# Soft mixture of experts on eight half-height tiles, with a combine stage of two batches at once

## The chip, the cores and the metric

The kernel runs on one core of one Trainium2 chip. The metric is the device time of one launch in microseconds (us). A time beside a kernel is the median of several timed runs; every row of a trace belongs to one profiled execution, with its own time. Of the engines, PE is TensorE's matrix multiply and PEld its load of stationary weights, DVE is VectorE, ACT is ScalarE, POOL is GpSimd, and SP is SyncE, which here issues DMAs only.

## The reference

One transformer layer over 16 batches, each of 16 image tokens and 512 text tokens of width 192: embeddings, an attention with 64 landmarks and 12 heads, and a soft mixture of 64 experts, both with a residual. The change touches the last part, in which x is the normalised token array of a batch, D = 192, n = 64 experts and H = 768:

```python
logits = jnp.einsum('bmd,dnp->bmnp', xn, phin)
d = jax.nn.softmax(logits, axis=1)                     # dispatch, over tokens
c = jax.nn.softmax(logits.reshape(b_, m_, n_ * p_), axis=-1)   # combine, over experts
xs = jnp.einsum('bmd,bmnp->bnpd', xn, d)
h = jax.nn.gelu(jnp.einsum('bnpd,ndh->bnph', xs, w1) + b1[None, :, None, :], approximate=False)
ys = jnp.einsum('bnph,nhd->bnpd', h, w2) + b2[None, :, None, :]
y = jnp.einsum('bnpd,bmnp->bmd', ys, c)
...
h = h + _L0_ffn_ref(_layernorm(h, axis=-1), ...)
```

All data is float32. The two weight arrays of the experts are 64 x 192 x 768 and 64 x 768 x 192 numbers, 75.5 MB together, and each is read once.

## The kernel before

The program has six stages, one after another: setup, landmarks, pseudo-inverse, attention (with the router of the mixture in it), experts, combine. The token array `h` stays on the core from the first stage to the last.

**Attention and router.** A loop takes a batch per turn; the router of batch b runs one turn behind the attention of batch b + 1. On DVE a turn ends with `tail3` (the two softmaxes' shifts; ACT then takes the exponentials, `eD` for the dispatch and `eC` for the combine weights), `norms` (an inverse square root in integer and float steps for the next layer norm), `tail4` (the sums of `eC` over the experts and their reciprocals, kept in `rsum` for the last stage) and `tail5` (copies of the transposed combine weights to `CT`, which go to memory as `router_rows`). PE's own `tail5` transposes the experts' inputs `xs` and then `eC` (lines 1509 to 1514); it waits for `eC_in`, the exponentials. PE takes its instructions in the order of the code, and so does every other engine.

**Experts.** The loop at line 1860 runs 8 turns of two groups, u = 0 and u = 1, of four experts each. Weights of a group lie in `w1[u]` and `w2[u]`, 2304 KB each, loaded by SP's queue (`load_experts`): the load of the next turn into `w1[u]` waits until `layer1` of that u is done (`first[u]`), the one into `w2[u]` until `layer2` is done (`second[u]`). SP issues in the order w1[0], w2[0], stores of group 0, w1[1], w2[1], stores of group 1. `layer1` multiplies the 16 inputs of each expert (padded to 32) by its weights and adds the bias through a fourth product with a row-picking matrix. The four experts of a group are four tiles of the array, 64 rows by 32 columns: the expert j takes row half j % 2 and column quarter j. So of the eight such tiles of the array four are at work, with moving widths of 512 and 256. ACT then takes the gelu, PE transposes the hidden values in six blocks, DVE copies them (`hT`), `layer2` multiplies them on four tiles of 128 x 32, and DVE copies the result (`ys`), which four stores of 16 x 192 take to `expert_rows`. In a turn PE does layer1(0), layer1(1), layer2(0), layer2(1).

**Combine.** After the last store the results are loaded back (`Y`, line 1990), the bias `b2` too, and the combine weights `CT` of a batch at a time. DVE adds `b2` to `Y`'s rows of a batch; PE multiplies `CT` (64 rows by 128 columns stationary) by them, five products a batch (four tiles of 128 tokens and one of 16); DVE scales each by `rsum` and adds it to `h` (line 2045); POOL issues the stores of the output, two a batch. Matmuls in float32 leave two records each in the trace.

## Time and profile before

| what | value |
| --- | --- |
| median of 3 runs | 1685.03 us (1681.7 to 1687.27) |
| profiled execution | 1686.15 us, of which the span from first to last instruction is 1684.5 us |
| mean granted TensorE clock | 0.884 of full speed |
| busy share of the span | PE 81%, DVE 61%, ACT 43%, POOL 28% |
| experts stage | 1391.95 to 1608.50 us of the span |
| combine stage | 1612.00 to 1684.40 us of the span |

The profiled execution lies 1.1 us above the median of the runs, and 1.65 us of its time lie outside the span.

### The profile page before, as it was taken

The numbers are of one execution on the slowest core, as the hardware profiler recorded it, in microseconds if no ns is written. First come the engines' busy times: TensorE is split into PE (matmuls) and PEld (weight loads), VectorE is DVE, ScalarE is ACT, GpSimd is POOL, SyncE is SP. The second block draws the span as 40 slices with busy tenths as digits, with TensorE's granted clock in tenths as the row PEclk, the third lists the DMA queues.
The fourth block names the chain that finished last, engine by engine and source line by source line (L and its number), as shares of the span: only waits on it lengthen the run. The fifth ranks groups of instructions, "written<-read, shape, count | busy, mean of one in ns | idle before, by whom it ended". The sixth has DMA issues, their size and how long they took to land. (4 is left out here: it accounts for less than half of the span.)

```text
span 1684.5 us, 37466 instructions
## 1 busy us (share of the span) xinstructions
PE 1366.5 (81%) x13448; PEld 930.1 (55%) x13448; DVE 1033.7 (61%) x2866; ACT 723.5 (43%) x1518; POOL 471.9 (28%) x561
## 2 busy tenths in 40 slices
PE   5037988899888998899987988989889867767668
PEld 3025666666666666899974544545545432323245
DVE  4846888878888864666655776767767740101034
ACT  2124666556656644444534455554554531101100
POOL 3366566656665600222001110100111000000013
PEclk9558999989999979999988999999999978989865
DMA  5012122222222200000003000000100008898833
GB/s 105 21 45 76 55 78 72 64 61 68 74 70 63 70 20 23 17 22 22 23 15 143 17 29 19 29 19 16 29 19 16 16 7 355 320 372 331 328 94 135
DMA packets 45271, 141.35 MB, mean 84 GB/s; under 512 B 9013, under 2 KB 20890, under 8 KB 40986
## 3 DMA queue, kind: packets, MB, share of 16 engines
q1 hardware_dynamic: 29426, 108.29, 17.6%
q0 software_dynamic: 14592, 31.67, 6.9%
q8 instruction: 62, 1.02, 0.2%
q10 hardware_dynamic: 1176, 0.25, 0.1%
q14 instruction: 15, 0.12, 0.0%
HBM read 118.89 MB, written 21.28 MB: 83 GB/s over the span
## 5 line engine op out<-in xcount | busy, mean ns | idle before, releaser
L690 PE MATMUL psum<-lm_k,lm_ql 128*128 128x64 f32 (+1 forms) x384 | 122.2, 449 | 12.4 <-ACT lm_p L875 12.2
L669 PE MATMUL psum<-lm_hnT,late_room 96*128 96x288 f32 (+1 forms) x384 | 116.7, 453 | 13.9 <-ACT lm_hnT L794 13.9
L1922 PE MATMUL psum<-ex_w,ex_xg 64*32 64x512 f32 (+1 forms) x768 | 87.8, 597 | 46.6 <-DMA ex_w<-in_L_ffn_w 41.6
L1961 DVE COPY ex_hT<-psum 128x768 f32<-128x768 f32 x16 | 15.3, 958 | 162.5 <-PE psum L1932 162.5
L690 PEld LDWEIGHTS psum<-lm_k,lm_ql 128*128 128x128 f32 x384 | 68.3, 200 | 67.5 <-issue 54.7
L1700 DVE TENSOR_REDUCE at_neg<-psum 128x12 f32<-128x768 f32 (+1 forms) x80 | 76.0, 951 | 39.1 <-PE psum L1414 33.9
L875 ACT ACTIVATE lm_p<-psum,lm_small 128x576 f32<-128x576 f32 x96 | 70.4, 734 | 67.0 <-DVE lm_small L992 67.0
L669 PEld LDWEIGHTS psum<-lm_hnT,late_room 96*128 96x128 f32 x384 | 77.5, 212 | 35.1 <-ACT lm_hnT L794 17.6
L1954 ACT ACTIVATE ex_hs<-psum 128x768 f32<-128x768 f32 x16 | 13.0, 811 | 185.8 <-PE psum L1922 185.8
L1589 ACT ACTIVATE at_e<-at_e 128x768 f32<-128x768 f32 (+1 forms) x80 | 67.0, 837 | 58.5 <-DVE at_e L1701 57.4
L1413 PE MATMUL psum<-at_kl,at_qb 128*128 128x512 f32 (+1 forms) x160 | 84.9, 612 | 6.2 <-DMA at_qb<-q_rows 5.0
L1423 PE MATMUL psum<-const,at_e 128*128 128x128 f32 x480 | 69.2, 281 | 23.0 <-ACT at_p1T L1584 19.2
L1193 PE MATMUL psum<-pi_r,pi_q 64*64 64x80 f32 (+1 forms) x2304 | 83.9, 226 | 4.7 <-DVE pi_r L1245 4.6
L1584 ACT ACTIVATE at_p1T<-psum 128x256 f32<-128x256 f32 (+3 forms) x160 | 60.2, 427 | 58.4 <-PE psum L1423 58.1
L1212 ACT ACTIVATE pi_q<-psum 128x480 f32<-128x480 f32 x96 | 54.7, 570 | 68.0 <-PE psum L1186 68.0
L1193 PEld LDWEIGHTS psum<-pi_r,pi_q 64*64 64x64 f32 x2304 | 80.0, 133 | 6.6 <-DVE pi_r L1245 6.6
L1922 PEld LDWEIGHTS psum<-ex_w,ex_xg 64*32 64x32 f32 x768 | 25.0, 120 | 100.3 <-issue 48.9
L996 DVE COPY lm_p3T<-psum 128x512 f32<-128x512 f32 x96 | 65.9, 686 | 23.2 <-PE psum L707 23.2
L992 DVE TENSOR_REDUCE lm_small<-psum 128x1 f32<-128x576 f32 x96 | 71.0, 751 | 12.7 <-PE psum L690 12.7
L1701 DVE TENSOR_TENSOR at_e<-psum,at_neg 128x768 f32<-128x768 f32 (+1 forms) x80 | 76.4, 955 | 2.8
L1380 POOL COPY h<-at_hw 128x768 f32 (+1 forms) x16 | 13.2, 826 | 220.9 <-DVE at_hw L1730 220.9
L1423 PEld LDWEIGHTS psum<-const,at_e 128*128 128x128 f32 x480 | 53.8, 142 | 38.5 <-ACT at_p1T L1584 25.9
(289 smaller groups left out, 3382.9 us busy)
## 6 DMA issues: line engine op xcount, KB each, us to landing
ex_w<-in_L_ffn_w SPq DMA_DIRECT2D x32, 2304.0 KB, 12.6
q_rows<-lm_q SPq DMA_DIRECT2D x16, 528.0 KB
at_qb<-q_rows SPq DMA_DIRECT2D x16, 528.0 KB, 3.5
out<-h POOLq DMA_DIRECT2D x16, 384.0 KB, 2.9
attn_rows<-lm_x SPq DMA_DIRECT2D x16, 192.0 KB
pi_x_in<-attn_rows SPq DMA_DIRECT2D x16, 192.0 KB, 2.7
router_rows<-at_CT SPq DMA_DIRECT2D x16, 132.0 KB, 2.3
co_CT<-router_rows SPq DMA_DIRECT2D x16, 132.0 KB, 2.5
```

Of the source, the lines that this page charges most:

```text
L669: last = nc.tensor.matmul(ps[:, bank(product), 0:width], c.wT[:, e, lo:lo + P], hnT[:, e, c0:c0 + width], start=(e == 0), stop=(e == 1))
L690: last = nc.tensor.matmul(ps[:, bank(f"sim3_{p}") + c0 // 512, 0:n], ql[:, 2 * p:2 * p + 2, :], src[:, c0:c0 + n], start=True, stop=True)
L875: nc.scalar.activation(p3[:, p % 3, :], src, ACT.Exp, bias=small[:, 3, p:p + 1], accum_out=small[:, 4, p:p + 1]).then_inc(exp3, 1)
L992: nc.vector.tensor_reduce(small[:, 3, p:p + 1], src, AX.X, ALU.max, negate=True).then_inc(max3, 1)
L996: nc.vector.tensor_copy(p3T[:, 0:TT, p, :], ps[:, bank(f"p3T_{p}"), :].rearrange("p (k m) -> p k m", m=HW)).then_inc(S.free(f"p3T_{p}"), 1)
L1193: last = nc.tensor.matmul(bb[s][at, p, lo:EV], q[at, s, p, 0:M], r[at, s, p, lo:EV], start=True, stop=True)
L1413: nc.tensor.matmul(out[0:n, 0:512], qb[:, 0, c0:c0 + n], klf[:, 0:512], start=True, stop=True)
L1423: last = nc.tensor.transpose(out[:, P * p:P * p + P], e1[:, k, HW * p:HW * p + HW], c.ident)
L1589: nc.scalar.activation(e1[0:n, k, :], e1[0:n, k, :], ACT.Exp).then_inc(exp_in, 1)
L1700: ch.link(nc.vector.tensor_reduce(neg[0:n, k % 2, :], src, AX.X, ALU.max, negate=True))
L1701: nc.vector.tensor_tensor(e1[0:n, k, :].rearrange("p (h m) -> p h m", m=M), src, neg[0:n, k % 2, :].unsqueeze(2).to_broadcast([n, NH, M]), ...
L1922: last = nc.tensor.matmul(hid[u][R32 * j:R32 * j + R32, c0:c0 + n], x, w, start=(k == 0), stop=(k == 3))
```

## The change

The change has three parts.

First, in the router the combine weights are divided by their sum at once. `tail4` on DVE moves ahead of most of `norms` (whose first steps become `norms_begin`), multiplies `eC` by the reciprocals in two more instructions and signals `eC_scaled`; PE's `tail5` waits for this in place of `eC_in`. The buffer `rsum` and its clearing are gone.

Second, in the experts stage each expert's hidden width is split into two parts of 384. Row half q takes all the rows of its own experts, and the column quarter g = 2a + part holds both row halves: the eight tiles of 64 x 32 are all used, the two row halves of one column quarter writing to different banks of PSUM. The moving weights of a part are three numbers out of every six. The order on PE becomes layer1(0), layer2(0), layer1(1), layer2(1). A group's results go out in one store of 128 x 192 in place of four. When SP has issued all the weights it also loads the combine weights of 14 of the 16 batches, `b2` twice, and the results of the first 56 experts; then come the last two stores, and after them the results of the last 8 experts, half from SP's queue and half from ACT's.

Third, the combine stage takes two batches at once, batch 2i in the lower and 2i + 1 in the upper half of the rows, in banks of their own. DVE adds `b2` to all results in two instructions and then does 20 units of one addition each (16 of 128 x 2 x 384, 4 for the image tokens), without a scale. The stage is unrolled. The stores of the output are issued by SP (16) and ACT (16, and 4 for the image tokens), none by POOL.

The core of the diff:

```diff
-            nc.gpsimd.memset(c.rsum[:], 1.0).then_inc(room_cleared, 1)
...
-                te.wait_ge(eC_in, b + 1)
+                te.wait_ge(eC_scaled, b + 1)
...
-            def norms(b):
+            def norms_begin(b):
 
                 ch.link(nc.vector.tensor_scalar(t1[:], mv[:, :, 1], 1e-24, 1e-29, ALU.mult, ALU.add))
                 ch.link(nc.vector.scalar_tensor_tensor(v192[:], mv[:, :, 1], float(H), t1[:], ALU.mult, ALU.max))
-                rsqrt(nc, ch, rn[:], t1[:], v192[:])
+                for j in range(2):
+                    rsqrt_step(nc, ch, rn[:], t1[:], v192[:], j)
+
+            def norms(b):
+
+                for j in range(2, RSQRT_STEPS):
+                    rsqrt_step(nc, ch, rn[:], t1[:], v192[:], j)
+                ch.wait()
                 nc.vector.scalar_tensor_tensor(shift[:], mv[:, :, 0], -1.0, rn[:], ALU.mult, ALU.mult).then_inc(normed, 1)
...
-                at = c.rsum[:, bass.ds(b, 1), :].rearrange("p b k -> p (b k)")
-                ch(nc.vector.reciprocal(at[:, 0:TT], sumC[:, 0:TT]))
-                ch(nc.vector.reciprocal(at[0:NI, TT:TILES], sumC[0:NI, TT:TILES]))
+                ch(nc.vector.reciprocal(negC[:, 0:TT], sumC[:, 0:TT]))
+                ch.link(nc.vector.reciprocal(negC[0:NI, TT:TILES], sumC[0:NI, TT:TILES]))
+                nc.vector.tensor_tensor(eC[:, 0:TT, :], eC[:, 0:TT, :], negC[:, 0:TT].unsqueeze(2).to_broadcast([P, TT, NE]), ALU.mult)
+                nc.vector.tensor_tensor(eC[0:NI, TT:TILES, :], eC[0:NI, TT:TILES, :],
+                                        negC[0:NI, TT:TILES].unsqueeze(2).to_broadcast([NI, 1, NE]), ALU.mult).then_inc(eC_scaled, 1)
...
                     tail3(i - 1)
                 if tail:
+                    norms_begin(i)
+                if router:
+                    tail4(i - 1)
+                if tail:
                     norms(i)
                 if router:
-                    tail4(i - 1)
...
-    hid = [ps[:, 2 * u:2 * u + 2, :].rearrange("p k n -> p (k n)") for u in range(2)]
+    half = F // 2
+    hid = [ps[:, 2 * u:2 * u + 2, 0:half] for u in range(2)]
...
+    def results(queue, q, n0, n1):
+
+        queue.dma_start(c.Y[M * q + n0:M * q + n1], c.y_dram[n0:n1, q:B:2, :]).then_inc(c.y_in, 16)
...
-                for j in range(G):
-                    sp.dma_start(c.y_dram[bass.ds(i * (2 * G) + (G * u + j), 1)].rearrange("n b d -> (n b) d"),
-                                 ys[R32 * j:R32 * j + B, u, :]).then_inc(ys_out[u], 16)
+                sp.dma_start(c.y_dram[bass.ds(i * (2 * G) + G * u, G)].rearrange("n b d -> (n b) d"), ys[:, u, :]
+                             ).then_inc(ys_out[u], 16)
...
+            for i in range(B // 2 - 1):
+                sp.dma_start(c.CT[i], c.c_dram[2 * i:2 * i + 2].rearrange("b n t -> (b n) t")).then_inc(c.ct_in, 16)
+            for q in range(2):
+                sp.dma_start(c.b2[M * q:M * q + M], t["L0_ffn_b2"]).then_inc(c.b2_in, 16)
+            for u in range(2):
+                sp.wait_ge(ys_out[u], DMA + 16 * (turns - 1))
+            for q in range(2):
+                results(sp, q, 0, NE - 2 * G)
             for u in range(2):
                 store(turns - 1, u)
             for u in range(2):
-                sp.wait_ge(ys_out[u], DMA + 16 * G * turns)
+                sp.wait_ge(ys_out[u], DMA + 16 * turns)
+            results(sp, 0, NE - 2 * G, NE)
...
-                for c0, n in ((0, 512), (512, F - 512)):
-                    for k in range(4):
-                        for j in range(G):
-                            rows, a = slice(M * (j % 2), M * (j % 2) + M), j // 2
-                            x = xg[rows, u, k, a, :] if k < 3 else pick[rows, u, a, :]
-                            w = w1[u][rows, a, F * k + c0:F * k + c0 + n] if k < 3 else c.b1[rows, c0:c0 + n]
-                            last = nc.tensor.matmul(hid[u][R32 * j:R32 * j + R32, c0:c0 + n], x, w, start=(k == 0), stop=(k == 3))
+                for k in range(4):
+                    for a in range(G // 2):
+                        for part in range(2):
+                            for q in range(2):
+                                rows, g = slice(M * q, M * q + M), 2 * a + part
+                                x = xg[rows, u, k, a, :] if k < 3 else pick[rows, u, a, :]
+                                w = w1[u][rows, a, F * k:F * k + F] if k < 3 else c.b1[rows, :]
+                                w = w.rearrange("p (n s c) -> p s n c", s=2, c=3)[:, part]
+                                out = hid[u][R32 * g:R32 * g + R32, q, :].rearrange("p (n c) -> p n c", c=3)
+                                last = nc.tensor.matmul(out, x, w, start=(k == 0), stop=(k == 3))
                 last.then_inc(first[u], 1)
...
-                    last = nc.tensor.transpose(flip[:, P * f:P * f + P], hs[:, u, f:F:FC], c.ident)
+                    at = half * (f // 3) + f % 3
+                    last = nc.tensor.transpose(flip[:, P * f:P * f + P], hs[:, u, at:half * (f // 3) + half:3], c.ident)
...
-                        last = nc.tensor.matmul(ps[R32 * j:R32 * j + R32, 6 + u, 0:H], hT[:, u, f, R32 * j:R32 * j + R32],
-                                                w2[u][:, j, f, :], start=(f == 0), stop=(f == FC - 1))
+                        g = 2 * (j // 2) + f // 3
+                        last = nc.tensor.matmul(ps[R32 * j:R32 * j + R32, 6 + u, 0:H],
+                                                hT[:, u, 3 * (j % 2) + f % 3, R32 * g:R32 * g + R32], w2[u][:, j, f, :],
+                                                start=(f == 0), stop=(f == FC - 1))
...
-                layer1(i, 0)
-                layer1(i, 1)
-                layer2(i, 0)
-                layer2(i, 1)
+                for u in range(2):
+                    layer1(i, u)
+                    layer2(i, u)
...
+            for u in range(2):
+                sc.wait_ge(ys_out[u], DMA + 16 * turns)
+            results(sc, 1, NE - 2 * G, NE)
...
+            sp.dma_start(c.CT[turns - 1], c.c_dram[B - 2:B].rearrange("b n t -> (b n) t")).then_inc(last_ct, 16)
+            for i in range(turns):
+                sp.wait_ge(added, tile_unit(i, 0) + 1)
+                for q in range(2):
+                    dst = t["out"][2 * i + q, NI:NI + 2 * P, :].rearrange("(k p) h -> p k h", p=P)
+                    sp.dma_start(dst, c.h[:, TT * (2 * i + q):TT * (2 * i + q) + 2, :]).then_inc(tiles_stored, 16)
+            sp.wait_ge(tiles_stored, 16 * B)
...
+            def claim(n):
+                if n >= 4:
+                    te.wait_ge(added, n - 3)
+
+            def tiles(i, part):
+                n = tile_unit(i, part)
+                claim(n)
+                for k in range(2):
+                    c0 = NI + P * (2 * part + k)
+                    for q in range(2):
+                        rows = slice(M * q, M * q + M)
+                        last = nc.tensor.matmul(banks(n)[:, q, H * k:H * k + H], c.CT[i][rows, c0:c0 + P], Y[rows, i, :],
+                                                start=True, stop=True)
+                last.then_inc(full, 1)
...
+            te.wait_ge(c.ct_in, 16 * (turns - 1))
+            te.wait_ge(last_ct, 16)
+            for i in range(turns):
+                te.wait_ge(y_full, 1 if i == 0 else 2)
+                tiles(i, 0)
+                tiles(i, 1)
+                if i % 2:
+                    images(i // 2)
...
+            def rows(i0, i1):
+
+                nc.vector.tensor_tensor(Y[:, i0:i1, :], Y[:, i0:i1, :], c.b2.unsqueeze(1).to_broadcast([P, i1 - i0, H]), ALU.add
+                                        ).then_inc(y_full, 1)
+
+            def tiles(i, part):
+                n = tile_unit(i, part)
+                ve.wait_ge(full, n + 1)
+                h = c.h[:, 2 * TT * i:2 * TT * i + 2 * TT, :].rearrange("p (q k) h -> p q (k h)", q=2)[:, :, W * part:W * part + W]
+                nc.vector.tensor_tensor(h, banks(n), h, ALU.add).then_inc(added, 1)
...
+            ve.wait_ge(c.y_in, 64)
+            ve.wait_ge(c.b2_in, 32)
+            rows(0, 1)
+            rows(1, turns)
```

Where instructions move, the order on three engines is the following. On DVE, a turn of the attention loop before, from the last steps of `norms` (lines 150 to 156 are its square-root steps) to the reciprocals of `tail4`:

```order
L154 SCALAR_TENSOR_TENSOR at_t<-at_t,at_v 128x5
L72 REGISTER_ALU
L156 SCALAR_TENSOR_TENSOR at_rn<-at_t,at_rn 128x5
L72 REGISTER_ALU
L1758 SCALAR_TENSOR_TENSOR at_shift<-at_mv,at_rn 128x5
L1780 TENSOR_REDUCE at_sumC<-at_eC 128x4
L1781 TENSOR_REDUCE at_sumC<-at_eC 16x1
L72 REGISTER_ALU
L1783 ISA
L1783 RECIPROCAL rsum<-at_sumC 128x4
L1784 ISA
L1784 RECIPROCAL rsum<-at_sumC 16x1
```

And after, from the last step of `norms_begin` on:

```order
L150 TENSOR_SCALAR at_rn<-at_t 128x5
L1792 TENSOR_REDUCE at_sumC<-at_eC 128x4
L1793 TENSOR_REDUCE at_sumC<-at_eC 16x1
L72 REGISTER_ALU
L1794 RECIPROCAL at_negC<-at_sumC 128x4
L1795 RECIPROCAL at_negC<-at_sumC 16x1
L72 REGISTER_ALU
L1796 TENSOR_TENSOR at_eC<-at_eC,at_negC 128x256
L1797 TENSOR_TENSOR at_eC<-at_eC,at_negC 16x64
L152 TENSOR_TENSOR at_t<-at_rn 128x5
L72 REGISTER_ALU
L154 SCALAR_TENSOR_TENSOR at_t<-at_t,at_v 128x5
```

The sums and reciprocals stood behind all steps of the root; now they and the two multiplications stand behind its first steps, and the rest follows.

On PE, one turn of the experts' loop before (`ex_w_0` and `ex_w_1` are the weights of u = 0 and u = 1, L1922 is layer1, L1932 the transposes and L1939 layer2):

```order
L1922 MATMUL psum<-ex_w_0,ex_xg 32x512 x12
L1922 MATMUL psum<-ex_b,ex_pick 32x512 x4
L1922 MATMUL psum<-ex_w_0,ex_xg 32x256 x12
L1922 MATMUL psum<-ex_b,ex_pick 32x256 x4
L1922 MATMUL psum<-ex_w_1,ex_xg 32x512 x12
L1922 MATMUL psum<-ex_b,ex_pick 32x512 x4
L1922 MATMUL psum<-ex_w_1,ex_xg 32x256 x12
L1922 MATMUL psum<-ex_b,ex_pick 32x256 x4
L1932 MATMUL psum<-const,ex_hs 128x128 x6
L1939 MATMUL psum<-ex_w_0,ex_hT 32x192 x24
L1932 MATMUL psum<-const,ex_hs 128x128 x6
L1939 MATMUL psum<-ex_w_1,ex_hT 32x192 x24
```

And after, where L1954 is layer1, L1965 the transposes and L1973 layer2:

```order
L1954 MATMUL psum<-ex_w_0,ex_xg 32x384 x24
L1954 MATMUL psum<-ex_b,ex_pick 32x384 x8
L1965 MATMUL psum<-const,ex_hs 128x128 x6
L1973 MATMUL psum<-ex_w_0,ex_hT 32x192 x24
L1954 MATMUL psum<-ex_w_1,ex_xg 32x384 x24
L1954 MATMUL psum<-ex_b,ex_pick 32x384 x8
L1965 MATMUL psum<-const,ex_hs 128x128 x6
L1973 MATMUL psum<-ex_w_1,ex_hT 32x192 x24
```

layer1 of group 1 stood between layer1 and the transposes of group 0; now each group is finished before the next begins, and layer1 has one width.

On SP's queue, the end of the experts' stage and the start of the last before, from the end of the loop:

```order
L1888 REGISTER_ALU
L1888 COMPARE_AND_BRANCH
L1885 DMA expert_rows<-ex_ys 16x192 x8
L1878 UNCONDITIONAL_BRANCH
L1987 UNCONDITIONAL_BRANCH
L1990 DMA co_Y<-expert_rows 64x3072
L1991 DMA co_b<-in_L_ffn_b 64x192
L1992 UNCONDITIONAL_BRANCH
```

And after, from the end of the loop to the output's first stores:

```order
L1908 REGISTER_ALU
L1908 COMPARE_AND_BRANCH
L1913 DMA late_room<-router_rows 128x528 x4
L1913 DMA landk<-router_rows 128x528 x3
L1915 DMA late_room<-in_L_ffn_b 64x192 x2
L1897 DMA V<-expert_rows 56x8x192 x2
L1905 DMA expert_rows<-ex_ys 128x192 x2
L1897 DMA V<-expert_rows 8x8x192
L1899 UNCONDITIONAL_BRANCH
L2023 UNCONDITIONAL_BRANCH
L2025 DMA late_room<-router_rows 128x528
L2030 DMA out<-h 128x2x192 x16
```

The combine weights, the bias and most of the results stood behind the last store and a barrier; now they stand ahead of it, behind the last weights.

## Rows read from the trace of the kernel before

**Rows 1.** Windows: three stages; busy us (xcount) by engine, granted clock, DMA share, GB/s.

```profile
core 0: us, PE busy (x) PEld busy (x) DVE busy (x) ACT busy (x) POOL busy (x), PEclk, DMA share, GB/s
958.70:1358.10 399.40, 352.48 (x2071) 205.00 (x2070) 279.38 (x807) 208.36 (x442) 45.43 (x74) 0.94 0.07 21
1391.95:1608.50 216.55, 156.74 (x1888) 71.28 (x1888) 21.03 (x32) 22.66 (x24) 7.08 (x32) 0.87 0.83 331
1612.00:1684.40 72.40, 57.66 (x160) 40.62 (x160) 33.62 (x96) 0.00 (x0) 21.13 (x32) 0.50 0.39 131
```

**Rows 2.** Timeline, experts: start, us, engine, line, what [idle before <- releaser].

```profile
1391.95 0.41 SPq L1854 DMA_DIRECT2D ex_w<-in_L_ffn_w  x1
...
1435.20 1.08 PE L1932 MATMUL psum<-const,ex_hs 128*128 128x128 f32 x6
1435.35 0.81 ACT L1954 ACTIVATE ex_hs<-psum 128x768 f32<-128x768 f32 x1 [13.42 <-PE psum L1922]
...
1437.33 2.16 PE L1939 MATMUL psum<-ex_w,ex_hT 128*32 128x192 f32 x48 [1.05 <-DVE ex_hT L1961]
...
1439.55 0.41 SPq L1857 DMA_DIRECT2D ex_w<-in_L_ffn_w  x1
...
1443.63 2.78 PE L1922 MATMUL psum<-ex_w,ex_xg 64*32 64x512 f32 x24
...
1448.39 0.61 PE L1922 MATMUL psum<-ex_b,ex_pick 64*32 64x256 f32 x8
...
1454.65 5.34 PE L1922 MATMUL psum<-ex_w,ex_xg 64*32 64x512 f32 x24 [5.65 <-DMA ex_w<-in_L_ffn_w]
```

**Rows 3.** Windows of the experts' stage, columns as in rows 1.

```profile
1449.50:1463.50 14.00, 8.85 (x70) 3.08 (x70) 0.00 (x0) 1.02 (x2) 0.58 (x3) 0.76 1.02 418
1400.00:1430.00 30.00, 21.25 (x276) 9.80 (x272) 2.63 (x4) 3.71 (x4) 1.33 (x6) 0.94 0.95 381
```

**Rows 4.** DMA issues: queue, xcount, KB each, median us from issue to landing.

```profile
ex_w<-in_L_ffn_w SPq DMA_DIRECT2D x32, 2304.0 KB, 12.6
...
co_Y<-expert_rows SPq DMA_DIRECT2D x1, 768.0 KB, 6.5
```

**Rows 5.** Timeline, from the last experts to the first product of combine.

```profile
1608.15 0.36 DVE L1964 COPY ex_ys<-psum 128x192 f32<-128x192 f32 x1 [2.28 <-PE psum L1939]
1612.00 0.54 SPq L1990 DMA_DIRECT2D co_Y<-expert_rows  x1
...
1619.83 57.66 PE L2022 MATMUL psum<-co_yb,co_CT 64*128 64x192 f32 x160 [11.74 <-DMA co_CT<-router_rows]
```

**Rows 6.** Groups by line and form, attention, DVE: busy us, mean ns | idle before.

```profile
L1701 DVE TENSOR_TENSOR at_e<-psum,at_neg 128x768 f32<-128x768 f32 x52 | 49.8, 957 | 1.8
```

**Rows 7.** Timeline, the end of combine.

```profile
1677.53 0.40 DVE L2045 SCALAR_TENSOR_TENSOR h_img<-psum,rsum,h_img 16x192 f32<-16x192 f32 x1
1678.35 0.79 POOL L2004 DMA_DIRECT2D out<-h  x1 [2.28 <-DVE h_img L2045]
1679.13 0.52 POOL L2006 DMA_DIRECT2D out<-h_img  x1
```

**Rows 8.** Timeline, router's end in one turn of attention, DVE and PE.

```profile
1219.57 0.42 DVE L1774 TENSOR_TENSOR at_eC<-at_rt,at_negC 128x256 f32<-128x256 f32 x1
1219.92 0.21 DVE L1775 TENSOR_TENSOR at_eC<-at_rt,at_negC 16x64 f32<-16x64 f32 x1
...
1220.65 0.17 DVE L150 TENSOR_SCALAR at_rn<-at_t 128x5 int32<-128x5 int32 x1
...
1221.61 0.87 PE L1511 MATMUL psum<-const,at_xs 128*128 128x128 f32 x3 [1.41 <-ACT at_xs L1584]
...
1222.73 0.41 DVE L1780 TENSOR_REDUCE at_sumC<-at_eC 128x4 f32<-128x256 f32 x1
...
1223.54 0.15 DVE L1784 RECIPROCAL rsum<-at_sumC 16x1 f32 x1
```

**Rows 9.** Timeline, pseudo-inverse, PE: products on 64 x 64 tiles.

```profile
700.21 1.05 PE L1193 MATMUL psum<-pi_r,pi_q 64*64 64x80 f32 x24 [0.58 <-DVE pi_r L1245]
```

**Rows 10.** Groups by line and form, weight loads of PE: busy us, mean ns.

```profile
L1423 PEld LDWEIGHTS psum<-const,at_e 128*128 128x128 f32 x402 | 44.4, 140 | 29.7 <-ACT at_p1T L1584 25.2 <-issue 3.9
...
L1932 PEld LDWEIGHTS psum<-const,ex_hs 128*128 128x128 f32 x96 | 14.2, 234 | 5.7 <-issue 5.7
```

127 lines of the change are left out of this document (53 added, 74 removed).

## The prediction

> **What bounds the kernel now.** I read the windows of the three stages first [rows 1]. In the 399.4 us of attention PE is busy for 352, at a clock of 0.94. In the experts' 216.55 us PE is busy for 157 and the 16 DMA engines for 0.83 of the time at 331 GB/s. In combine's 72.4 us the clock is 0.50 all through, and PE is busy for 58 and DVE for 34.
>
> Then the timeline of the experts [rows 2]. layer2(0) starts at 1437.33, and at its end, 1439.55, SP issues the next w2[0]. At 1454.65 layer1(1) starts, when w1[1], issued just behind, has landed: PE stood idle for 5.65 us, and works slowly (24 records in 5.34 us, where those at 1443.63 took 2.78). It is a ring: w2[0] can be loaded only after layer2(0), which stands in PE's order behind layer1(1), which waits for w1[1], which stands in SP's queue behind w2[0]. Meanwhile the DMA engines run dry in each turn: when full they move 418 GB/s [rows 3], so that a load of 2304 KB (2.36 MB) takes 5.64 us, two 11.3; from 1439.55 to 1454.65 there are 15.1, of which 3.8 are the first transfer's start and the last one's landing. Neither PE nor the DMA engines bound this stage, but the order of the two. That a load takes 12.6 us from issue to landing [rows 4] says that they queue behind one another.
>
> Behind it stands a handoff in series [rows 5]: the last copy at 1608.15, the results loaded from 1612.00 on, the first product at 1619.83. Then PE at half clock paces combine.
>
> **Experts, part by part.** layer1 takes 1443.63 to 1449.00 at full clock, 5.4 us, with four tiles at once [rows 2]. A tile now takes four products of 512 columns and four of 256, 3072 columns; on eight tiles it takes four of 384, 1536: half, 2.7 us. Whole chain of a group: layer1 2.7, gelu 0.81 and hops between engines, 0.3 by estimate, transposes to the end of layer2 4.3 (1435.20 to 1439.49), together 8.1. The two loads of a group take 11.3, so the chain is shorter. In the new order of PE, w2[0] is asked for without a wait for w1[1], which is then already in the queue; at any time two or more loads stand in it. So I let the stream run without a gap from the first issue at 1391.95: 30 loads (the first two landed earlier) by 5.64 are 169.3, 13 stores of 98 KB 3.1, start and landing 3.8: the last weights land at 1568.2. Behind them in the queue come 1.89 MB of combine weights, 4.5 us at 418 GB/s and 15 at the 121 GB/s of the `co_Y` load (768 KB in 6.5 us) [rows 4]; I take 5, since their pieces are 2 KB long. The bias adds 0.3. The results of 56 experts, 0.69 MB, cost 1.6 at 418 and 5.7 at 121 GB/s; their pieces are those of `co_Y`, but its 6.5 holds a start and a landing: 3.7. The last stores 0.5. This makes 1577.7. layer2 of the last group, 1.8 us after 1568.2 at full clock and 4.0 at half, is covered by these transfers; without them it would stand on the path. From there to the first product: the results of 8 experts go through a landing again, 3.5 at least (as the stores from 1608.51 to 1612.00) and 7.8 at most (1612.00 to 1619.83) [rows 5], 4.4 taken, nearer to the small transfer. First product at 1582 in place of 1619.83: **-37.8**.
>
> The shorter waits also change the clock. Here the sum needs nothing of it: with layer1 at half clock (5.4, as at 1454.65) the chain is 10.8, still under 11.3; with all of it at half clock (the 4.3 hold 3.2 of matrix work and become 7.5) it is 14, over it. PE would be busy for 2.7 + 1.08 + 2.16 = 5.9 of 11.3 us, 53%, where now 157 of 216.55, 72%, go with a clock of 0.87 [rows 1], so the clock is the open part of it.
>
> **Combine.** 20 units on DVE, each an addition of 128 x 768 numbers out of PSUM, which took 0.957 us in attention [rows 6]: 1.0 with a hop, 20 us. PE has four products a unit. Now 80 products (160 records) take 57.66 us [rows 1], 0.72 each with their waits; layer1's first three products of 512 columns a tile, 5.34 us at half clock [rows 2], make 0.67 for 192 columns. Two row halves at once give 1.33 a unit at half clock and 0.67 at full. In the experts the clock stands at 0.87 over the stage in spite of the idle stretch in each turn, so it comes back each time; in combine, whose products fill half the rows of the array, it stays at 0.50 [rows 1]. The new ones fill all rows, so I take the experts' case: four units at 1.33, the rest at 1.0, and 1.3 for the first unit's products: 22.6, between 20.4 (DVE alone) and 28 (half clock to the end). Now it is 58.1, from 1619.83 to the last addition's end at 1677.93 [rows 7]: **-35.5**. The output is 6.3 MB, 15 us at 418 GB/s, issued along the way; it stays hidden. The last store is issued straight behind the last addition in place of two issues of POOL, 0.79 and 0.52: **-1**.
>
> **Attention.** `tail4` on DVE can start after L150, when ACT's exponentials are there, at 1220.85 [rows 8]. Sums and reciprocals took 0.96 (1222.73 to 1223.69), the two multiplications have the shapes of L1774 and L1775, 0.42 and 0.21, less overlap: 1.55, so `eC_scaled` comes at 1222.4. PE's transposes began at 1221.61 and would have to wait 0.84 us more, a hop of 0.05 with it, since `xs` stands behind the same wait. Behind PE queue the transposes of `eC` and the next batch's products. In 15 turns that is 12.6. A turn has other waits of PE (352 busy of 399.4 us leave 3.6 in each of the 13 turns of 30.7 [rows 1]), which a delay may shorten: bounds 0 and 12.6; no row decides, I take the middle, **+6**. The later rest of `norms` ends about 1.9 us later, with ACT's next normalisation behind it; this lies mostly in the same delay.
>
> **Sum.** -37.8 - 35.5 - 1 + 6 = -68.3; span 1684.5 to 1616.2, with the 1.65 outside it 1617.9 beside the profiled 1686.15; on the median's scale, 1.1 lower, **1617**.
>
> **Rivals.**
>
> *Row halves take turns.* The trace shows tiles of 64 x 64 at once, 24 records of 80 columns in 1.05 us [rows 9], but not two row halves that write the same 32 or 128 columns. If they share a port to PSUM, layer1 stays at 5.4 (chain 10.8) and combine costs 2.67 a unit at half clock, 54.6 with its start in place of 22.6: **1649**. For it: nothing but the missing row.
>
> *The stage keeps its pace.* If PE, or its clock, or a wait I have not seen leaves a group at 13.5 us (216.55 / 16), the last copy stays at 1608.5; then stores 3.5 and 4.4 make the first product 1616.4 in place of 1582: +34, **1651**. Against it: the ring is opened. For it: the clock.
>
> *The stream is slower when it doesn't pause.* The 30 us from 1400 ran at 381 GB/s [rows 3]: 72.1 MB (30 loads and 13 stores) take 189 in place of 172.4, +17, **1634**.
>
> The Trainium skill, "DMA: Bandwidth & Descriptors", section "Where 436 GB/s comes from", says that for transfers between HBM and the core's memory the HBM side binds, at about 358 GB/s: by it the stream is an estimated 201 us, +29, 1646. The 418 GB/s over 14 us speak against it here, so of this rival's chance I leave it 0.01.
>
> *Slower than before: the strided weights.* layer1's moving operand takes three of six numbers. No row shows such a moving operand; for stationary ones the strided L1932 takes 234 ns a load and the contiguous L1423 140 [rows 10], 1.7 times. At 1.7 layer1 is 4.5 and the chain 9.9, hidden under 11.3. The chain decides from 11.3 us on; the whole gain is gone when a group takes 4.3 us more (68 over 16), 15.6, layer1 10.2, 3.8 times. With 4 times (10.8) a group takes 16.2, 78 us more in all, and the time is **1695**.
>
> On this the Trainium skill, "SBUF — State Buffer", section "Door 1: The DMA port swizzle", speaks of lines of 16 bytes that want two accesses each for full rate. Runs of 12 bytes in 24 have two on average; by it I would expect a size nearer 1 than 4.
>
> *The change does nothing:* only if loads, combine and clock all stayed; 1 in 100.
>
> **How the numbers follow.** Forecast 0.75, with its own range 1606 (combine 20.4, attention 0, results and combine weights at 418 GB/s) to 1634 (attention 12.6, combine 28, results at 121 GB/s, 7.8 to the first product); slower stream 0.06; row halves in turns 0.08; same pace 0.07; strided 0.03; nothing 0.01. From 1604 to 1650 takes in all but the same pace, the strided case, no change and some of the forecast's ends, together under 0.2. About 0.3% (5 us) is what a measurement can tell from no change: faster 0.96, same 0.01, slower 0.03.
>
> **What would show it.** In the trace after: DMA share near 1.0 and above 400 GB/s from 1392 to 1568; no idle of PE behind `ex_w` before layer1 of u = 1 with an empty queue; layer1 of 64 records in about 2.7 us at full clock; combine's first product near 1582 and a DVE unit each 1.0 us; a wait of `xs`'s transposes on DVE. It is wrong if the clock of the experts' stage falls so far that a chain passes 11.3 us, if layer1 takes over 5 us at full clock, if combine's clock stays at 0.50 with 1.33 a unit, or if attention grows by more than 13 us.

## The result, and the profile after

The changed kernel takes 1626.07 us (median of 4 runs, 1612.79 to 1627.06) beside 1684.31 for the kernel before in the same comparison: a ratio of 0.9635, 95% interval 0.9583 to 0.9688. A second comparison gave 1632.78 (6 runs, 1621.4 to 1635.27) and a ratio of 0.9669 (0.9643 to 0.9695). The forecast was 1617 with a range of 1604 to 1650. Runs of the changed kernel lie up to 14 us apart, and no profile shows what set the 1612.79 apart.

The profiled execution has a span of 1624.9 us, 59.6 less than before. I cut both spans at the same three events: the first issue of an expert's weights (in the attention stage), the third (the first one of the experts' stage), and combine's first product.

| stretch | before | after | difference | forecast |
| --- | --- | --- | --- | --- |
| start to first weight issue | 884.9 | 884.2 | -0.7 | 0 |
| attention, to the third weight issue | 507.0 | 528.4 | +21.4 | +6 |
| experts and handoff, to combine's first product | 227.9 | 188.7 | -39.1 | -37.8 |
| combine to the end of the span | 64.7 | 23.6 | -41.1 | -36.5 |

So three terms came out near their forecast, and the one called open at both ends, attention, cost three and a half times as much. These are the windows of the changed kernel, with the columns of [rows 1]: eleven turns of attention, the experts' stage up to the end of the weight stream, and combine:

```profile
969.29:1322.94 353.65, 306.92 (x1749) 173.83 (x1749) 241.16 (x705) 177.33 (x376) 40.55 (x66) 0.92 0.07 21
1412.59:1588.10 175.51, 113.76 (x1836) 56.74 (x1837) 19.73 (x30) 22.65 (x24) 7.08 (x32) 0.91 1.01 418
1601.00:1624.80 23.80, 17.84 (x160) 14.10 (x160) 19.20 (x21) 0.00 (x0) 0.00 (x0) 0.86 0.82 273
```

The DMA engines are full for 175 us at 418 GB/s, where they had moved 331 over the whole stage. The timeline of a group in the experts' stage answers to [rows 2] (L1954 is layer1, L1965 the transposes, L1973 layer2):

```profile
1450.76 3.65 PE L1973 MATMUL psum<-ex_w,ex_hT 128*32 128x192 f32 x48 [1.05 <-DVE ex_hT L1998]
...
1455.73 2.64 PE L1954 MATMUL psum<-ex_w,ex_xg 64*32 64x384 f32 x48 [1.32 <-DMA ex_w<-in_L_ffn_w]
1458.16 1.01 PE L1954 MATMUL psum<-ex_b,ex_pick 64*32 64x384 f32 x16
1459.30 0.81 ACT L1988 ACTIVATE ex_hs<-psum 128x768 f32<-128x768 f32 x1 [9.30 <-PE psum L1954]
...
1460.16 0.96 PE L1965 MATMUL psum<-const,ex_hs 128*128 128x128 f32 x6 [0.99 <-ACT ex_hs L1988]
...
1462.17 2.16 PE L1973 MATMUL psum<-ex_w,ex_hT 128*32 128x192 f32 x48 [1.05 <-DVE ex_hT L1998]
```

PE still waits for weights ahead of each layer1 (1.32 us here), but as the follower of a stream that never stops. The clock falls now and then: the layer2 at 1450.76, granted 0.50 for most of its time, took 3.65 us, the one at 1462.17, at full clock, took 2.16. layer1 takes 3.44 us at full clock (1455.73 to 1459.17), not 2.7.

The handoff answers to [rows 5]:

```profile
1582.25 3.37 PE L1954 MATMUL psum<-ex_w,ex_xg 64*32 64x384 f32 x48 [2.78 <-DMA ex_w<-in_L_ffn_w]
...
1588.14 0.88 SPq L1897 DMA_DIRECT2D V<-expert_rows  x2
...
1589.84 3.60 PE L1973 MATMUL psum<-ex_w,ex_hT 128*32 128x192 f32 x48 [1.05 <-DVE ex_hT L1998]
1593.49 0.36 DVE L2001 COPY ex_ys<-psum 128x192 f32<-128x192 f32 x1 [3.71 <-PE psum L1973]
1597.68 0.31 SPq L1897 DMA_DIRECT2D V<-expert_rows  x1
...
1600.63 1.83 DVE L2085 TENSOR_TENSOR V<-V,late_room 128x192 f32<-128x192 f32 x2 [6.79 <-DMA V<-expert_rows]
1601.33 5.49 PE L2046 MATMUL psum<-V,late_room 64*128 64x192 f32 x32 [7.89 <-DMA late_room<-router_rows]
```

The results of the first 56 experts are asked for at 1588.14, while PE has the last group before it. From the last copy's end at 1593.85 the store takes until 1597.68 and the last load until 1600.63. And combine:

```profile
1603.02 0.96 DVE L2092 TENSOR_TENSOR h<-psum,h 128x768 f32<-128x768 f32 x1 [0.56 <-PE psum L2046]
...
1604.30 0.96 DVE L2092 TENSOR_TENSOR h<-psum,h 128x768 f32<-128x768 f32 x1 [0.32 <-PE psum L2046]
...
1613.15 3.53 DVE L2092 TENSOR_TENSOR h<-psum,h 128x768 f32<-128x768 f32 x4
...
1620.93 0.94 DVE L2098 TENSOR_TENSOR h_img<-psum,h_img 16x768 f32<-16x768 f32 x1
1622.03 0.52 ACTq L2078 DMA_DIRECT2D out<-h_img  x1
```

The first units wait for PE, 1.28 us apart (0.96 and 0.32); later ones follow one another on DVE, 0.88 us each. First product to last addition: 20.5 us. The clock stands at the lower of its two levels (0.50 of full speed) for about the first 6 us, and at the upper one behind:

```profile
1601.33:1607.78 6.45, 6.45 (x40) 5.41 (x40) 4.92 (x5) 0.00 (x0) 0.00 (x0) 0.53 0.41 135
1607.78:1619.20 11.42, 11.30 (x122) 8.66 (x120) 11.29 (x15) 0.00 (x0) 0.00 (x0) 1.00 1.02 340
```

From the last addition to the end of the span there are 3.0 us, where there were 6.6 [rows 7].

**Where attention lost 21 us.** The groups of PE over eleven turns (968.96 to 1306.87 before, 969.29 to 1322.94 after) tell it, since hardly any group but the following has another busy or idle time than before. Before (busy us, mean ns | idle before):

```profile
L1438 PE MATMUL psum<-at_p1T,at_zb 128*32 128x512 f32 x132 | 29.3, 806 | 0.0
L1438 PE MATMUL psum<-at_p1T,const 128*32 128x512 f32 x132 | 22.6, 592 | 0.0
L1511 PE MATMUL psum<-const,at_xs 128*128 128x128 f32 x33 | 9.6, 429 | 15.3 <-ACT at_xs L1584 15.3
```

After, the same three:

```profile
L1443 PE MATMUL psum<-at_p1T,at_zb 128*32 128x512 f32 x132 | 33.9, 918 | 0.0
L1443 PE MATMUL psum<-at_p1T,const 128*32 128x512 f32 x132 | 28.6, 781 | 0.0
L1516 PE MATMUL psum<-const,at_xs 128*128 128x128 f32 x33 | 8.2, 376 | 22.7 <-DVE at_eC L1797 22.7
```

The wait ahead of `xs`'s transposes grew from 15.3 to 22.7 us, 0.67 a turn, and DVE's multiplication ends it now. Behind the transposes stand the products of L1443 (L1438 before), attention's output, and they became slower by 10.6 us (51.9 to 62.5), while the transposes themselves became 1.4 shorter. 7.4 + 10.6 - 1.4 = 16.6, against 15.7 for the eleven turns as a whole (337.9 to 353.7; records overlap a little). The mean clock fell from 0.94 to 0.92. A turn of the kernel before, and the first two turns of the changed one, show that this mean hides two kinds of turn:

```profile
968.96:999.68 30.72, 27.13 (x159) 15.73 (x159) 21.50 (x63) 16.03 (x36) 3.69 (x6) 0.94 0.07 22
969.29:1002.07 32.78, 28.54 (x159) 15.96 (x159) 21.92 (x65) 16.14 (x36) 3.69 (x6) 0.90 0.07 21
1002.07:1033.65 31.58, 27.33 (x159) 15.62 (x159) 21.92 (x65) 16.13 (x36) 3.69 (x6) 0.95 0.07 21
```

Read in windows of half a microsecond, each of the eleven turns of before has one stretch at the lower clock, all equally long. In the changed kernel six turns (31.4 to 31.7 us each) have a stretch of that length, and five (32.8 to 33.0 us) one of twice the length. Together they are 37.5 us at the lower clock before and 54.6 after. The 17.1 us more, at half speed, are worth 8.5, and with the 7.4 of waits make 15.9, where the eleven turns grew by 15.7.

### The profile page after: what moved, and what is told of

Read it like the earlier page. It is cut to its first block and busy times, and to the rows that moved or that the text cites. A ratio compares the mean times of both kernels' runs of the same rounds, so it can differ in the third digit from the quotient of the medians.

```text
span 1624.9 us, 36871 instructions
## 1 busy us (share of the span) xinstructions
PE 1296.5 (80%) x13448; PEld 890.3 (55%) x13448; DVE 1025.7 (63%) x2824; ACT 725.2 (45%) x1518; POOL 452.2 (28%) x528
## 5 line engine op out<-in xcount | busy, mean ns | idle before, releaser
L674 PE MATMUL psum<-lm_hnT,late_room 96*128 96x288 f32 (+1 forms) x384 | 116.7, 453 | 13.9 <-ACT lm_hnT L799 13.9
L1998 DVE COPY ex_hT<-psum 128x768 f32<-128x768 f32 x16 | 15.3, 958 | 121.2 <-PE psum L1965 121.2
L1428 PE MATMUL psum<-const,at_e 128*128 128x128 f32 x480 | 68.7, 280 | 23.0 <-ACT at_p1T L1589 19.2
L1954 PE MATMUL psum<-ex_w,ex_xg 64*32 64x384 f32 x768 | 49.1, 647 | 34.3 <-DMA ex_w<-in_L_ffn_w 29.3
L1428 PEld LDWEIGHTS psum<-const,at_e 128*128 128x128 f32 x480 | 53.6, 141 | 38.2 <-ACT at_p1T L1589 25.9
L1191 PE MATMUL psum<-pi_ev 64*64 64x80 f32 x1920 | 69.7, 229 | 0.0
```

The source lines that it names most:

```text
L674: last = nc.tensor.matmul(ps[:, bank(product), 0:width], c.wT[:, e, lo:lo + P], hnT[:, e, c0:c0 + width], start=(e == 0), stop=(e == 1))
L1191: last = nc.tensor.matmul(a[s][at, p, :], x[at, s, p, 0:M], x[at, s, p, :], start=True, stop=True)
L1428: last = nc.tensor.transpose(out[:, P * p:P * p + P], e1[:, k, HW * p:HW * p + HW], c.ident)
```

## The experiments

The stretches are those of the table above, read from the timeline of one profiled execution of each kernel. no_norm and dve_only leave the division of the combine weights out of the result.

| kernel | median us (range) | ratio to before, 95% | attention | experts and handoff | combine |
| --- | --- | --- | --- | --- | --- |
| changed, again | 1632.78 (1621.4 to 1635.27) | 0.9669 (0.9643 to 0.9695) | 528.5 | 188.7 | 23.6 |
| no_norm | 1606.26 (1601.19 to 1612.7) | 0.9517 (0.9493 to 0.954) | 508.5 | 188.0 | 22.5 |
| dve_only | 1601.75 (1599.9 to 1610.36) | 0.95 (0.9475 to 0.9526) | 508.1 | 188.6 | 22.6 |
| split | 1615.5 (1604.02 to 1620.03) | 0.9557 (0.9525 to 0.9588) | 518.1 | 188.2 | 22.6 |
| old_order | 1634.1 (1632.45 to 1637.42) | 0.9696 (0.9674 to 0.9718) | 527.8 | 200.0 | 23.3 |
| four_tiles | 1622.38 (1619.32 to 1629.86) | 0.9631 (0.9596 to 0.9665) | 527.6 | 188.9 | 23.5 |
| contiguous | 1633.33 (1629.18 to 1638.03) | 0.9683 (0.9659 to 0.9706) | 528.5 | 190.9 | 22.9 |
| no_preload | 1631.55 (1623.26 to 1635.81) | 0.967 (0.9633 to 0.9707) | 527.7 | 192.4 | 23.4 |
| early | 1595.52 (1592.82 to 1599.66) | 0.947 (0.945 to 0.949) | 502.5 | 188.9 | 23.0 |
| early_split | 1589.86 (1580.92 to 1602.54) | 0.9441 (0.9403 to 0.9479) | 497.4 | 188.7 | 23.0 |
| order_alone | 1652.26 (1651.33 to 1656.13) | 0.9816 (0.9793 to 0.9839) | 507.6 | 193.1 | 64.6 |

The totals of one kernel spread by 5 to 22 us. The stretches are steadier (attention 528.4 and 528.5 in two profiles of the changed kernel, and the experts' stretch 188.0 to 188.9 in the seven profiles whose experts' stage is that of the changed kernel) and carry the verdicts on single stages; the first weight issue lies between 877 and 894 us in these profiles, whatever the edit.

### What attention's price is made of

For comparison, the changed kernel itself:

> The changed kernel as it is, for comparison with the variants beside it: 1626 us, with a spread of 1613 to 1627 as measured so far. If the attention stage's price hangs on where the stretch of low clock falls in a turn, its fast executions (near 1613) should show a turn near 31.5 us and its slow ones near 32.2.

Its median came out 6 us above the first one. The thought that faster executions have shorter turns was not borne out: the profiled one, 1621.4 us, has 528.5 in attention as the one of 1627.06 had 528.4, and differs from it ahead of that.

**no_norm.**

```diff
-                te.wait_ge(eC_scaled, b + 1)
+                te.wait_ge(eC_in, b + 1)
...
                 if tail:
                     norms_begin(i)
+                    norms(i)
                 if router:
                     tail4(i - 1)
-                if tail:
-                    norms(i)
-                if router:
                     tail5(i - 1)
```

(and the two multiplications left out)

> Router as before the change: tail4 behind norms again, no multiplication of the combine weights, and TensorE's transposes wait for the exponentials alone. The division of the combine weights by their sum is left out. Whatever the mechanism, this gives the whole price of the attention part: its turn should go back from 32.15 to 30.7 us, 21 us less over 15 turns, so about 1605 us.

Attention went back to 508.5 us: the part costs 20 us there, and 26.5 in the medians (1632.78 to 1606.26).

**dve_only.** The multiplications write `aside`, and PE waits for `eC_in`; VectorE's order is the changed one.

```diff
-                te.wait_ge(eC_scaled, b + 1)
+                te.wait_ge(eC_in, b + 1)
...
-                nc.vector.tensor_tensor(eC[:, 0:TT, :], eC[:, 0:TT, :], negC[:, 0:TT].unsqueeze(2).to_broadcast([P, TT, NE]), ALU.mult)
-                nc.vector.tensor_tensor(eC[0:NI, TT:TILES, :], eC[0:NI, TT:TILES, :],
+                nc.vector.tensor_tensor(aside[:, 0:TT, :], eC[:, 0:TT, :], negC[:, 0:TT].unsqueeze(2).to_broadcast([P, TT, NE]), ALU.mult)
+                nc.vector.tensor_tensor(aside[0:NI, TT:TILES, :], eC[0:NI, TT:TILES, :],
...
```

> VectorE's order and work as in the changed kernel, but the two multiplications write into a buffer that nothing reads, and TensorE's transposes wait for the exponentials alone; the division is left out of the result. Theory 1 (the price is TensorE's longer wait ahead of the transposes of xs, and the lower clock behind it): about 1606 us, a turn of 30.8. Theory 2 (the price is the later rest of norms on VectorE, which delays ScalarE's next normalisation): unchanged, about 1626 us, a turn of 32.1.

508.1 us, as theory 1 had it: with all of VectorE's additional work and its later `norms`, attention costs nothing more. Theory 2 falls. Its groups over eleven turns (966.95 to 1305.41) are those of before again:

```profile
L1444 PE MATMUL psum<-at_p1T,at_zb 128*32 128x512 f32 x132 | 30.4, 840 | 0.0
L1444 PE MATMUL psum<-at_p1T,const 128*32 128x512 f32 x132 | 22.9, 600 | 0.0
L1517 PE MATMUL psum<-const,at_xs 128*128 128x128 f32 x33 | 9.1, 409 | 15.1 <-ACT at_xs L1590 15.1
```

The wait is 15.1, and L1444's products (L1443 in the changed kernel) are at 53.3 in place of 62.5; the clock is at the lower level for 37.5 us, as before the change. So PE's wait on VectorE is the cause, and the slower products behind it come with it.

**split.**

```diff
-                te.wait_ge(eC_scaled, b + 1)
-                for k in range(3):
+                te.wait_ge(eC_in, b + 1)
+                for k in range(2):
                     nc.tensor.transpose(one("xsT")[:, P * k:P * k + P], xs[:, k], c.ident)
+                te.wait_ge(eC_scaled, b + 1)
+                nc.tensor.transpose(one("xsT")[:, 2 * P:3 * P], xs[:, 2], c.ident)
```

> Two of the three transposes of xs go ahead of the wait for the scaled combine weights; the computation is complete. Theory 1: they fill 0.35 to 0.6 us of a wait that has grown by 0.66, so most of the price goes: 1608 to 1616 us, a turn of 30.9 to 31.5. Theory 2: unchanged, about 1626 us, a turn of 32.1.

1615.5, inside what theory 1 gave; attention gave back 10 of 20 us. Its waits are back to 16.1 us in eleven turns (15.1 and 1.0), but L1443 still takes 60.3: most of the slower products stayed. Filling the wait returned little more than the wait. These are its groups over eleven turns (969.07 to 1315.77):

```profile
L1443 PE MATMUL psum<-at_p1T,at_zb 128*32 128x512 f32 x132 | 33.2, 903 | 0.0
L1443 PE MATMUL psum<-at_p1T,const 128*32 128x512 f32 x132 | 27.1, 735 | 0.0
L1516 PE MATMUL psum<-const,at_xs 128*128 128x128 f32 x22 | 5.9, 360 | 15.1 <-ACT at_xs L1591 15.1
L1518 PE MATMUL psum<-const,at_xs 128*128 128x128 f32 x11 | 4.8, 433 | 1.0 <-DVE at_eC L1799 0.8
```

Three of the eleven turns still have the longer stretch at the lower clock (47.8 us in all), though the wait is nearly that of the kernel before. So the length of the wait alone does not say how long the clock stays low; what else does stays open.

**early and early_split.** On VectorE, `tail3` and `tail4` go ahead:

```diff
+                if router:
+                    tail3(i - 1)
                 if tail:
                     statistics(i)
                 if router:
-                    tail3(i - 1)
+                    tail4(i - 1)
                 if tail:
                     norms_begin(i)
-                if router:
-                    tail4(i - 1)
-                if tail:
                     norms(i)
```

early_split has split's edit on PE besides.

> On VectorE tail3 goes ahead of the layer norm's statistics and tail4 ahead of norms_begin; TensorE's wait is as in the changed kernel; the computation is complete. Theory 1 (TensorE's wait ahead of xs's transposes is the price): the scaled weights come about 0.8 us sooner, by norms_begin's four steps, and the exponentials of ScalarE about 0.9 sooner; the wait is back at that of before, attention takes about 508 us from its first weight load to the next in place of 528, 1605 to 1612 us in all. Rival (the norm behind it becomes late instead): 525 to 530, unchanged.

> As early, and two of the three transposes of xs ahead of the wait for the scaled weights. Theory 1: TensorE waits less than before the change; 500 to 508 us in attention, 1597 to 1608 in all, faster than both kernels. Rival: the waits behind it take back what it gives, 508 or more, no better than early.

Attention took 502.5 and 497.4 us, less than the 507.0 of the kernel before; the totals are 1595.52 and 1589.86, faster than both kernels, early_split by 5.6% against the kernel before (interval 5.2 to 6.0). early did better than I expected (1605 to 1612). The later end of `norms` took nothing back. Which of early's two moves, of `tail3` or of `tail4`, gives how much was not separated. In early three of the eleven turns (29.05 us each) have no stretch at the lower clock, and the other eight one (30.7). In the first six turns of early_split, 28.95 us each in place of 30.7, the clock never fell. The window of these turns:

```profile
962.99:1136.71 173.72, 156.22 (x954) 91.71 (x954) 133.10 (x385) 94.75 (x206) 22.14 (x36) 1.00 0.08 23
```

and the groups of PE in it:

```profile
L1443 PE MATMUL psum<-at_p1T,at_zb 128*32 128x512 f32 x72 | 12.6, 600 | 0.0
L1443 PE MATMUL psum<-at_p1T,const 128*32 128x512 f32 x72 | 12.4, 592 | 0.0
L1516 PE MATMUL psum<-const,at_xs 128*128 128x128 f32 x12 | 2.5, 286 | 2.3 <-ACT at_xs L1591 2.3
L1518 PE MATMUL psum<-const,at_xs 128*128 128x128 f32 x6 | 2.0, 329 | 1.4 <-DVE at_eC L1799 1.4
```

L1443's records take 0.6 us each throughout, and the two waits ahead of the transposes 0.6 us a turn together. In the five turns behind (1136.71 to 1290.74) the clock was 0.93 with the same waits (0.6 a turn); why it fell from there on stays open.

### What opened the experts' stage

**order_alone.** The kernel before, with one edit:

```diff
-                layer1(i, 0)
-                layer1(i, 1)
-                layer2(i, 0)
-                layer2(i, 1)
+                for u in range(2):
+                    layer1(i, u)
+                    layer2(i, u)
```

> The kernel before with one edit: TensorE's order layer1(0), layer2(0), layer1(1), layer2(1); four tiles, four stores a group, combine and attention as before. Theory order: the stream is full; from the first weight issue to the first product of combine about 194 us (188.7 and the loads behind the last store) in place of 227.9, so about 1652 us in all. Rival (eight tiles or the single store are needed too): 205 to 228 us, 1663 to 1685.

1652.26 us, and 193.1 in the stage: the order opens the ring by itself, and is worth 1.8% (1.6 to 2.1) with no other part of the change.

**four_tiles** and **old_order** take the other way round. four_tiles has the layer1 of the kernel before, line for line, in the new order; old_order is order_alone's edit reversed in the changed kernel.

> layer1 on four tiles as before (512 and 256 columns), in the new order, all else as changed. Theory order: the chain of a group becomes about 10.9 us at full clock, still under the 11.3 of its weights; the stage takes 190 to 200 us (the last group's layer1 is 2 us longer, and groups in low clock pass 11.3), 1628 to 1638 in all. Rival (the eight tiles carry the gain): over 210 us, above 1648.

> TensorE's order of before (layer1(0), layer1(1), layer2(0), layer2(1)) with eight tiles, all else as changed. From the first weight issue of the experts' stage to combine's first product the changed kernel takes 188.7 us, before 227.9. Theory order (the ring between the order of TensorE and that of the queue made the gap): the gap comes back, a turn falls from 27.5 only by what the two layer1 became shorter, to some 24.5: about 215 us in the stage, 1650 us in all. Rival (shorter layer1 is what keeps the stream full): 189 us, 1628 in all.

With four tiles the stage takes 188.9 us, as with eight: the eight tiles are worth nothing here. With eight tiles in the old order it takes 200.0, and not the 215 that I expected. The ring itself came back as I had it: from the issue of w2[1] at 1432.45 to that at 1580.25 six turns took 24.6 us each (expected 24.5), where before they took 27.5 and in the changed kernel 22.6. The 215 did not follow from that: eight turns of 2.9 us less, and 4 us for the preload and the single stores, lead from 227.9 to about 201. The totals of old_order and the changed kernel (1634.1 and 1632.78) are too near each other to show the 11 us. Of the 35 us that the order alone takes out (227.9 to 193.1), the shorter layer1 takes out some 24 by itself, by this subtraction (227.9, less 4 for the preload and the single stores, which are order_alone less four_tiles, to 200.0): layer1 stands inside the ring. The window from 1480 to 1570 for four_tiles:

```profile
1480.00:1570.00 90.00, 72.10 (x953) 35.27 (x948) 10.51 (x16) 11.61 (x12) 3.54 (x16) 0.96 1.02 423
```

and for old_order:

```profile
1480.00:1570.00 90.00, 51.45 (x848) 24.46 (x848) 8.24 (x13) 9.52 (x10) 3.10 (x14) 0.82 0.98 395
```

423 GB/s against 395, with PE busier in the kernel that is faster here (72 against 51 of 90 us). In the timeline of old_order PE still waits long for the second group's weights:

```profile
1492.38 3.87 PE L1954 MATMUL psum<-ex_w,ex_xg 64*32 64x384 f32 x48 [7.58 <-DMA ex_w<-in_L_ffn_w]
```

**contiguous.**

```diff
-                                w = w.rearrange("p (n s c) -> p s n c", s=2, c=3)[:, part]
-                                out = hid[u][R32 * g:R32 * g + R32, q, :].rearrange("p (n c) -> p n c", c=3)
+                                w = w[:, half * part:half * part + half]
+                                out = hid[u][R32 * g:R32 * g + R32, q, :]
...
-    sp.dma_start(c.w2[u][:], t["L0_ffn_w2"][bass.ds(e0, G)].rearrange("n (p c) d -> p n c d", c=FC)).then_inc(c.w2_in[u], 16)
+    w2 = c.w2[u][:].rearrange("p n (s c) d -> p (n s) (c d)", s=2)
+    sp.dma_start(w2, t["L0_ffn_w2"][bass.ds(e0, G)].rearrange("n (s p c) d -> p (n s) (c d)", s=2, c=FC // 2)).then_inc(c.w2_in[u], 16)
```

> The two parts of an expert's hidden width are contiguous halves, so that layer1's moving weights are 384 numbers in a row; the load of w2 puts the matching rows on each partition, in pieces of 2304 bytes in place of 4608. The computation is complete. Theory stride (three of six numbers is what makes layer1 3.45 us at full clock in place of 2.6): layer1 takes 2.6 us. Rival (two row halves that write the same columns hold each other up): layer1 stays at 3.45. The stage is bound by the stream, so the time moves by no more than the last group's 0.9 us, or becomes longer if the smaller pieces of w2 slow the stream: 1625 to 1632.

A layer1 of it at full clock:

```profile
1454.32 2.17 PE L1955 MATMUL psum<-ex_w,ex_xg 64*32 64x384 f32 x48 [1.95 <-DMA ex_w<-in_L_ffn_w]
1456.28 0.85 PE L1955 MATMUL psum<-ex_b,ex_pick 64*32 64x384 f32 x16
```

2.81 us (1454.32 to 1457.13) in place of 3.44: the stride of three in six costs 1.22 times. Row halves that write the same columns in different banks do not hold each other up: 1536 columns a tile in 2.81 us is about half of the 5.4 that four tiles took for 3072 [rows 2]. The stage took 190.9 us, 2 more, so nothing was won; its stream moved 418 GB/s from 1480 to 1570, where the changed kernel's moved 423.

**no_preload.** The loads of `CT`, `b2` and the results stand behind the last stores:

```diff
-            for i in range(B // 2 - 1):
-                sp.dma_start(c.CT[i], c.c_dram[2 * i:2 * i + 2].rearrange("b n t -> (b n) t")).then_inc(c.ct_in, 16)
-            for q in range(2):
-                sp.dma_start(c.b2[M * q:M * q + M], t["L0_ffn_b2"]).then_inc(c.b2_in, 16)
-            for u in range(2):
-                sp.wait_ge(ys_out[u], DMA + 16 * (turns - 1))
-            for q in range(2):
-                results(sp, q, 0, NE - 2 * G)
             for u in range(2):
                 store(turns - 1, u)
             for u in range(2):
                 sp.wait_ge(ys_out[u], DMA + 16 * turns)
+            for q in range(2):
+                results(sp, q, 0, NE - 2 * G)
             results(sp, 0, NE - 2 * G, NE)
+            for q in range(2):
+                sp.dma_start(c.b2[M * q:M * q + M], t["L0_ffn_b2"]).then_inc(c.b2_in, 16)
+            for i in range(B // 2 - 1):
+                sp.dma_start(c.CT[i], c.c_dram[2 * i:2 * i + 2].rearrange("b n t -> (b n) t")).then_inc(c.ct_in, 16)
```

> The results, the bias and the combine weights are loaded behind the last store, in place of ahead of it. Theory: 2.8 MB then stand on the path, 6.7 us at 418 GB/s and more in small pieces: from the first weight issue to the first product 194 to 200 us in place of 188.7, 5 to 11 us more in all. Rival (the path is TensorE's last group, and the loads are hidden anyway): unchanged.

192.4 us, 3.7 more, under the 5 to 11 expected, and too little for the totals to tell. The first product comes 13.9 us after the last copy and not 7.5 (1593.85 to 1601.33 in the changed kernel):

```profile
1592.82 0.36 DVE L1999 COPY ex_ys<-psum 128x192 f32<-128x192 f32 x1 [2.28 <-PE psum L1971]
1593.21 0.34 SPq L1905 DMA_DIRECT2D expert_rows<-ex_ys  x1
1594.88 1.34 SPq L1897 DMA_DIRECT2D V<-expert_rows  x3
...
1607.08 5.17 PE L2044 MATMUL psum<-V,late_room 64*128 64x192 f32 x30 [14.32 <-DMA late_room<-router_rows]
```

Its last store lands in 1.7 us (1593.21 to 1594.88) with nothing ahead of it in the queue, where the changed kernel's took 3.8. Of the 6.4 us between 13.9 and 7.5, 2.7 don't show in the stage, because here the last copy came sooner after the first issue (178.5 us, not 181.3): the last layer2 ran at full clock, and in the changed kernel's profile it took 3.60.

## Why the prediction was right, and where it wasn't

*The ring and its order* (experts, -37.8): right, -39.1. order_alone and four_tiles show that the order of PE is enough for it; old_order shows that the shorter layer1 alone, inside the ring, would have taken out some 24 us, so the two parts of the change overlap. The stream ran at 418 to 423 GB/s without a gap, so the slower stream falls. The rule of the Trainium skill in "DMA: Bandwidth & Descriptors", section "Where 436 GB/s comes from", that the HBM side holds such loads to some 358 GB/s, is not borne out on this one core: 418 over 175 us in the changed kernel, 423 over 90 in four_tiles. The rival that the stage keeps its pace falls too: a chain passes 11.3 us at no point that stops the stream, and with 72 of 90 us of PE's time in use four_tiles had a clock of 0.96.

*Eight tiles, layer1 of 2.7 us:* mis-sized. It is 3.44, because the moving operand has a stride, 2.81 without it. The strided rival was the right mechanism at 1.22 times where it needed 3.8. The lines of 16 bytes in the Trainium skill, "SBUF — State Buffer", section "Door 1: The DMA port swizzle", let me expect something nearer 1 than 4; the run agrees, with 1.22. It cost nothing, as the chain stayed under the stream.

*The handoff:* the sum was right (190.05 us from first issue to first product, 188.7 measured) for partly wrong reasons. I had the last group's layer2 covered by the transfers behind the last weights. It is the reverse: the results are asked for at 1588.14, and layer2 ends at 1593.4, since layer1 and layer2 of that group ran at a lower clock. So the path is PE, one store and one load. The transfers stand in PE's shadow but for the last store, which took 3.8 us behind them and 1.7 in no_preload without them.

*Combine:* -41.1 in place of -36.5, the largest term. The first units at 1.28 us (forecast 1.33) and the later ones at 0.88 (forecast 1.0) give 20.5 us (22.6). Two batches at once show at an equal clock: at 0.50 four products took 2.88 us before (four times 0.72) and 1.28 after, so row halves work at once. At that clock to the end the stage would take about 27 us from first product to last addition (1.7 to the first addition and 20 units of 1.28), so some 31 of the 37.6 us between 58.1 and 20.5 come from the pairing and the rest from the rise of the clock; this is an estimate from these rows, as no experiment takes the stage apart. The clock rose, as taken from the experts' stage, but that it did so because the products fill all rows is not shown. The end was mis-sized: 3.5 us less behind the last addition (6.6 to 3.0), not 1. Which of the queue, its issuing engine or the number of last stores gives that was not tried.

*Attention:* this is the step that failed: "other waits of PE ... which a delay may shorten ... I take the middle". None shortened: L1428, L1478 and the others waited as before, and the whole 0.67 us a turn stayed (forecast 0.84 at most). And I had no term for the clock behind the wait, which cost as much again: 17.1 us more at the lower clock in eleven turns, worth 8.5. So the stage went to +21.4, past my upper bound of 12.6 and past the 13 that I had named as a sign of being wrong. It is also why the time fell 9 us above the forecast; that it was not 15 is luck, since combine and the experts came out 4.6 and 1.3 us better than forecast. That a wait would rise, on which engine, and in front of which instruction were right, as dve_only shows.

## What to carry to other kernels

Where two queues are served in order, look for the ring before the bandwidth: a load that can be asked for only behind a wait for the load after it leaves the memory idle, and a change of four lines in the order was worth 1.8% here, while the faster product inside the ring, worth some 24 us in the old order, was worth nothing once the order was right. A wait put in front of TensorE in a loop costs more than its length, as the work behind it may run at the lower clock; it is cheaper to bring the producer's work forward on its own engine, which won 26 us of attention in early, than to fill the wait, which won 10 in split; both together won 31. Price a wait from the group of instructions behind it too.

## What the runs showed of the hardware that I had not expected

The granted clock of a loop can hang on half a microsecond of waiting: with the same instructions on PE a turn of attention took 32.15 us on average with waits of 2.1 us a turn ahead of the transposes (clock 0.92), 30.7 with 1.4 (0.94), and 28.95 with 0.6 (1.00), and for five later turns with the same 0.6 it was 0.93. The means hide steps: in the traces of this case a turn without a stretch at the lower clock took 28.9 to 29.1 us, one with a stretch 30.3 to 31.7, and one with the stretch twice as long 32.2 to 33.0. A store of 98 KB to memory and the load behind it took 3.8 and 2.9 us (1593.85 to 1597.68 to 1600.63); with nothing ahead in the queue such a store took 1.7.
